# A factorization-machine tower: order of the opening work, idle TensorE passes, and the engine that folds three tiles' sums

## The edit

- Tables of 1,000 rows (100 partitions) are loaded in two transfers, of 96 and 4 partitions; those of 1,250 rows stay at 112 and 13. The queues and the order of loads on them stay as they were.
- The flags of units 4 and 5 are made by ScalarE as relu(1 - |id - index|). The units are picked in the order 0, 1, 2, 4, 3, 5.
- On VectorE the selections and the dense low part come ahead of the folding of the first filter; its low part and that of a dense weight come later.
- Idle passes: 20 short ones at the start, 18 behind the picks and 6 once 11 gathers have landed, in place of the 14. The first transposes no longer wait for the first filter.
- Two of the four early quarters of the second filter are split after the first squares; the first group's low part is made in two pieces.
- Tiles 0 to 2 are folded by GpSimd in groups 22, 24 and 26; the last tile's fold stays on VectorE.

```diff
-FOLD_AT = {4: 0, 11: 1, 12: 2, 14: 3}
+
+FOLD_AT, FOLD_GROUPS = {4: 0, 11: 1}, {22: 0, 24: 1, 26: 2}
 Z_LO_RING = 2
 FIRST_GATHERS = 12
-WARM_UPS, WARM_AFTER = 14, 11
+WARM_AFTER = 11
+
+WARM_START, WARM_MIDDLE, WARM_ROWS = 20, 18, 6
...
-SPREAD_PARTS, MAGIC = 112, 1.5 * 2 ** 23
-ACT_UNITS = (4, 5)
+SPREAD_PARTS, MAGIC = (96, 112), 1.5 * 2 ** 23
+
+ACT_UNITS, UNIT_ORDER = (4, 5), (0, 1, 2, 4, 3, 5)
...
-                cuts = (0, SPREAD_PARTS, parts) if parts > SPREAD_PARTS else (0, parts)
+                cuts = (0, max(c for c in SPREAD_PARTS if c < parts), parts)
...
+            def fold_tile(t, step):
+
+                s_t = (s1, s2)[step // 2]
+                out = (f1[:, t * P:(t + 1) * P], f2b[:, t, :])[step // 2]
+                if t or step:
+                    pool.wait_ge(mlp_fold, 4 * t + step)
+                if step == 0:
+                    pool.wait_ge(c1_free, GROUPS_TILE * (t + 1))
+                if step == 2:
+                    pool.wait_ge(final_steps, 2 * GROUPS_TILE * (t + 1))
+                if step % 2 == 0:
+                    nc.gpsimd.tensor_tensor(out=s_half[:, :], in0=s_t[:, t, 0:2 * P], in1=s_t[:, t, 2 * P:4 * P],
+                                            op=ALU.add).then_inc(mlp_fold, 1)
+                else:
+                    nc.gpsimd.tensor_tensor(out=out, in0=s_half[:, 0:P], in1=s_half[:, P:2 * P],
...
+                    if g in FOLD_GROUPS:
+                        fold_tile(FOLD_GROUPS[g], c)
...
-                if c == 0 and hq == 0:
+                if chunk == 0 and hq == 0:
+                    pe.wait_ge(lo_first, 1)
+                elif chunk == 1 and hq == 0:
+                    pe.wait_ge(lo_ready, 1)
...
+            pe.wait_ge(pick_steps, 1)
+            for _ in range(WARM_START):
+                nc.tensor.matmul(banks[2][:, 0:P], ident_r[:, :], ident_r[:, :], start=True, stop=True)
...
-            for u in range(len(UNITS)):
+            for u in UNIT_ORDER:
                 pe.wait_ge(table_in[u], 16 * len(table_loads(u)))
-                pe.wait_ge(flagged, HALVES * (u + 1))
+                if u in ACT_UNITS:
+                    pe.wait_ge(flagged_act, ACT_UNITS.index(u) + 1)
+                else:
+                    pe.wait_ge(flagged, HALVES * (u + 1))
...
+            def keep_warm(passes):
+
+                for _ in range(passes):
+                    nc.tensor.matmul(ps_dve[0][:, :], ident_r[:, :], pick[:, :, :].rearrange("p k n -> p (k n)"),
+                                     start=True, stop=True)
+
+            pe.wait_ge(picked, 1)
+            keep_warm(WARM_MIDDLE)
...
-            pe.wait_ge(w0_ready, 1)
-            pe.wait_ge(w0_split, 1)
+            pe.wait_ge(most_gathered, 16 * WARM_AFTER)
+            keep_warm(WARM_ROWS)
             pe.wait_ge(dense_ready, 1)
-            pe.wait_ge(wt1_d_steps, 2)
-            pe.wait_ge(picked, 1)
-            pe.wait_ge(most_gathered, 16 * WARM_AFTER)
-            def keep_warm(passes):
-
-                for _ in range(passes):
-                    nc.tensor.matmul(ps_dve[0][:, :], ident_r[:, :], pick[:, :, :].rearrange("p k n -> p (k n)"),
-                                     start=True, stop=True)
-
-            keep_warm(WARM_UPS)
             turn(0)
             keep_warm(3)
             for kq in range(KQ):
                 pair_sums(0, kq)
+            pe.wait_ge(w0_ready, 1)
             tail_layer1(0)
             keep_warm(2)
+            pe.wait_ge(w0_split, 1)
...
+            act.wait_ge(index_made, 3)
+            for n, u in enumerate(ACT_UNITS):
+                act.wait_ge(id_spread, u + 1)
+                for half in range(HALVES):
+                    at = half * UNIT * P
+                    nc.scalar.activation(unit_flags[u][:, at:at + UNIT * P], unit_banks[u][:, 0:UNIT * P], ACT.Abs,
+                                         bias=half_index_neg[:, half:half + 1]).then_inc(flag_steps, 1)
+                act.wait_ge(flag_steps, HALVES * (n + 1))
+                nc.scalar.activation(unit_flags[u], unit_flags[u], ACT.Relu, bias=1.0, scale=-1.0).then_inc(flagged_act, 1)
+            act.wait_ge(dense_in, 16 * DENSE_DMAS)
+            parts = dense_n[:, :, :].rearrange("p t (r f) -> p t r f", f=DENSE)
+            nc.scalar.activation(parts[:, :, 0:3:2, :], dense_sb[:, :, :].unsqueeze(2).to_broadcast([P, TILES, 2, DENSE]),
+                                 ACT.Copy).then_inc(dense_high, 1)
+            nc.scalar.activation(wt1_d_hi[:, :], wt1_d[:, :], ACT.Copy)
+            nc.scalar.activation(wt1_d_r[0:DENSE_LO_AT, :], wt1_d[0:DENSE_LO_AT, :], ACT.Copy).then_inc(wt1_d_high, 1)
...
             tail = slice(TAIL_AT, ROWS)
             act.wait_ge(w0_steps, 3)
             nc.scalar.activation(w0t_hi[tail, :], w0t[tail, :], ACT.Copy)
             nc.scalar.activation(w0t_r[TAIL_AT:TAIL_LO_AT, :], w0t[TAIL_AT:TAIL_LO_AT, :], ACT.Copy).then_inc(w0t_high, 1)
             act.wait_ge(w0_steps, 4)
             nc.scalar.activation(w0q[:, :, :], w0m[:, :, :], ACT.Copy, scale=0.5).then_inc(w0_halved, 1)
-            act.wait_ge(dense_in, 16 * DENSE_DMAS)
-            parts = dense_n[:, :, :].rearrange("p t (r f) -> p t r f", f=DENSE)
-            nc.scalar.activation(parts[:, :, 0:3:2, :], dense_sb[:, :, :].unsqueeze(2).to_broadcast([P, TILES, 2, DENSE]),
-                                 ACT.Copy).then_inc(dense_high, 1)
-            nc.scalar.activation(wt1_d_hi[:, :], wt1_d[:, :], ACT.Copy)
-            nc.scalar.activation(wt1_d_r[0:DENSE_LO_AT, :], wt1_d[0:DENSE_LO_AT, :], ACT.Copy).then_inc(wt1_d_steps, 1)
+            act.wait_ge(dense_turned, 1)
+            nc.scalar.activation(dense_t[:, :], banks[1][0:DENSE_ROWS, 0:BATCH], ACT.Copy).then_inc(dense_ready, 1)
...
-            for i in range(HIGHS_EARLY):
-                w1_high(i)
+            w1_high(0)
             evacuate(0)
-            for i in range(HIGHS_EARLY, HALF_PIECES):
-                w1_high(i)
+            w1_high(1)
             for kq in range(SQUARED_BY_DVE):
                 square(0, kq)
             x_high_part(1)
             tail_high_part(1)
+            for i in range(HIGHS_EARLY, HALF_PIECES):
+                w1_high(i)
             high_part(0)
...
+            dve.wait_ge(id_steps, 4)
+            for n, u in enumerate(UNIT_ORDER):
+                first, step = UNITS[u]
+                fields = slice(first, first + (UNIT - 1) * step + 1, step)
+                rows = unit_masked[n % 2][:, 0:UNIT * ROWS_HALF * DIM].rearrange("p (i s d) -> p i s d", i=UNIT, s=ROWS_HALF)
+                dve.wait_ge(candidates, n + 1)
+                if n >= 2:
+                    dve.wait_ge(picked, n - 1)
+                nc.vector.tensor_tensor(out=rows, in0=unit_candidates(u),
+                                        in1=row_mask[:, fields, :].unsqueeze(3).to_broadcast([P, UNIT, ROWS_HALF, DIM]),
+                                        op=ALU.mult).then_inc(masked, 1)
+                dve.wait_ge(masked, n + 1)
+                nc.vector.tensor_reduce(out=emb[:, 0, fields, :], in_=rows.rearrange("p i s d -> p i d s"),
+                                        axis=mybir.AxisListType.X, op=ALU.add).then_inc(picked, 1)
+            dve.wait_ge(dense_high, 1)
+            nc.vector.tensor_tensor(out=dense_n[:, :, DENSE:2 * DENSE], in0=dense_sb[:, :, :],
+                                    in1=dense_n[:, :, 0:DENSE].bitcast(f32), op=ALU.subtract).then_inc(dense_staged, 1)
             dve.wait_ge(w0_in, 16 * W0_DMAS)
...
-            dve.wait_ge(id_steps, 4)
-            for u in range(len(UNITS)):
-                first, step = UNITS[u]
-                fields = slice(first, first + (UNIT - 1) * step + 1, step)
-                rows = unit_masked[u % 2][:, 0:UNIT * ROWS_HALF * DIM].rearrange("p (i s d) -> p i s d", i=UNIT, s=ROWS_HALF)
-                dve.wait_ge(candidates, u + 1)
-                if u >= 2:
-                    dve.wait_ge(picked, u - 1)
-                nc.vector.tensor_tensor(out=rows, in0=unit_candidates(u),
-                                        in1=row_mask[:, fields, :].unsqueeze(3).to_broadcast([P, UNIT, ROWS_HALF, DIM]),
-                                        op=ALU.mult).then_inc(masked, 1)
-                dve.wait_ge(masked, u + 1)
-                nc.vector.tensor_reduce(out=emb[:, 0, fields, :], in_=rows.rearrange("p i s d -> p i d s"),
-                                        axis=mybir.AxisListType.X, op=ALU.add).then_inc(picked, 1)
             dve.wait_ge(diag_summed, 1)
             nc.vector.tensor_tensor(out=w0q[0:FIELDS, 0, :], in0=w0m[0:FIELDS, 0, :], in1=banks[2][0:FIELDS, 0:MAPS],
                                     op=ALU.subtract).then_inc(w0_steps, 1)
-            dve.wait_ge(dense_high, 1)
-            nc.vector.tensor_tensor(out=dense_n[:, :, DENSE:2 * DENSE], in0=dense_sb[:, :, :],
-                                    in1=dense_n[:, :, 0:DENSE].bitcast(f32), op=ALU.subtract).then_inc(dense_staged, 1)
-            dve.wait_ge(w0_high, 1)
```

(86 more changed lines are left out.)

## The program it belongs to

```python
e = jnp.stack([tbl_f[ids[:, f]] for f in range(32)], axis=1)        # 512 x 32 x 32
def cin(x0, filters):
    prev, outs = x0, []
    for W in filters:                                              # W[0]: 1024 x 128, then 4096 x 128
        z = jnp.einsum('bhd,bmd->bhmd', x0, prev)
        b, h, m, d = z.shape
        cur = jax.nn.relu(jnp.einsum('bpd,pn->bnd', z.reshape(b, h * m, d), W[0]))
        prev = cur
        outs.append(cur)
    return jnp.sum(jnp.concatenate(outs, axis=1), axis=-1)          # 512 x 256
h = jnp.concatenate([cin(e, (filter_0, filter_1)), dense_ctx], axis=1)
h = jnp.maximum(h @ W_top1 + b_top1, 0.0)
h = jnp.maximum(h @ W_top2 + b_top2, 0.0)
y = h @ W_top3
```

## Baseline

| | us |
|---|---|
| median of 3 runs | 915.59 (913.98 to 916.6) |
| the profiled execution | 913.69, span 911.8 |
| TensorE matmul busy | 886.2 (97%) |
| VectorE busy | 776.5 (85%) |
| ScalarE busy | 764.2 (84%) |
| GpSimd busy | 722.2 (79%) |
| mean granted TensorE clock | 0.996 |

### One profiled run, no edit

The page is one execution under the profiler, slowest core; times in us unless marked ns, Lnnn a source line. Parts: engine busy times, 40 slices in busy tenths (PEclk is TensorE's granted clock), DMA queues, the critical chain, the costliest instruction groups (busy, mean ns, idle before and its releaser), DMA issues.

```text
span 911.8 us, 14538 instructions
## 1 busy us (share of the span) xinstructions
PE 886.2 (97%) x3955; PEld 722.4 (79%) x3955; DVE 776.5 (85%) x2399; ACT 764.2 (84%) x2460; POOL 722.2 (79%) x592
## 2 busy tenths in 40 slices
PE   7589999999999999999999999999999999999998
PEld 7468888888888788888888788888888878888874
DVE  6768888888888988889888988888888998888882
ACT  1398998888989888898988889998988888998862
POOL 6568888888888888898988889887777777777670
PEclk9899999999999999999999999999999999999999
DMA  8200000000000000000000000000000000000000
GB/s 231 74 3 4 3 4 4 3 4 3 4 3 4 3 4 3 5 3 4 3 4 4 4 3 3 4 2 1 1 1 1 1 1 1 0 1 1 2 0 1
DMA packets 11129, 9.22 MB, mean 10 GB/s; under 512 B 4326, under 2 KB 9718, under 8 KB 11047
## 3 DMA queue, kind: packets, MB, share of 16 engines
q1 hardware_dynamic: 5489, 4.98, 2.0%
q0 software_dynamic: 3520, 1.81, 1.2%
q10 hardware_dynamic: 2038, 1.50, 0.6%
HBM read 8.28 MB, written 0.00 MB: 9 GB/s over the span
## 4 chain that ended last, share of the span: by engine, by line
PE 90%; DVE 5%; issue 1%; ACT 1%; DMA 1%; ACTq 1%
PE bank L383 24%; PE bank L387 24%; PE bank L384 24%; PE bank L363 3%; PE bank L374 3%; PE bank L375 3%; PE bank L377 3%; DVE sb_acc L876 2%; DMA sb_w0t_b<-w_b 1%; PE bank L355 1%; PE bank L457 1%; DVE sb_w0m L854 1%; PE bank L369 1%; PE bank L510 1%; PE bank L448 1%
## 5 line engine op out<-in xcount | busy, mean ns | idle before, releaser
L643 ACT ACTIVATE sb_prod<-bank,sb_emb 128x128 f32<-128x128 f32 x2048 | 576.9, 376 | 88.0 <-PE bank L387 84.4
L876 DVE SCALAR_TENSOR_TENSOR sb_acc<-bank,sb_emb,sb_acc 128x128 f32<-128x128 f32 x1792 | 503.1, 343 | 48.7 <-PE bank L387 48.6
L383 PE MATMUL bank<-sb_w_hi,sb_c_hi 128*128 128x512 f32 x1024 | 403.6, 394 | 2.4 <-DVE sb_acc L876 1.7
L387 PE MATMUL bank<-sb_w_hi,sb_c_lo 128*128 128x512 f32 x1024 | 399.6, 390 | 0.0
L384 PE MATMUL bank<-sb_w_lo,sb_c_hi 128*128 128x512 f32 x1024 | 399.3, 390 | 0.0
L282 POOL TENSOR_TENSOR sb_gpair<-sb_prod 128x1024 f32<-128x1024 f32 x128 | 307.9, 2406 | 111.5 <-ACT sb_prod L643 111.5
L383 PEld LDWEIGHTS bank<-sb_w_hi,sb_c_hi 128*128 128x128 f32 x1024 | 192.5, 188 | 43.8 <-DVE sb_acc L876 3.2
L387 PEld LDWEIGHTS bank<-sb_w_hi,sb_c_lo 128*128 128x128 f32 x1024 | 192.2, 188 | 41.7 <-DVE sb_c_lo L812 0.4
L384 PEld LDWEIGHTS bank<-sb_w_lo,sb_c_hi 128*128 128x128 f32 x1024 | 192.6, 188 | 40.0
L285 POOL TENSOR_TENSOR sb_gsum<-sb_gpair 128x512 f32<-128x512 f32 x128 | 176.1, 1376 | 10.0
L273 POOL DMA_INDIRECT sb_emb<-tbl,sb_ids x110 | 106.3, 966 | 22.4 <-issue 8.5
(11 more groups left out here) (116 smaller groups left out, 453.7 us busy)
## 6 DMA issues: line engine op xcount, KB each, us to landing
sb_emb<-tbl,sb_ids POOLq DMA_INDIRECT x110, 2.4
sb_prod<-tbl SPq DMA_DIRECT2D x9, 125.0 KB
sb_wt<-W_top SPq DMA_DIRECT2D x2, 512.0 KB, 6.9
sb_prod<-tbl SPq DMA_DIRECT2D x3, 140.0 KB
sb_gpair<-tbl ACTq DMA_DIRECT2D x3, 140.0 KB
sb_gfold<-tbl ACTq DMA_DIRECT2D x2, 140.0 KB
sb_w0m<-w_a ACTq DMA_DIRECT2D x1, 256.0 KB
sb_w0m_b<-w_b ACTq DMA_DIRECT2D x1, 256.0 KB
```

The source lines that it names most:

```text
L383: nc.tensor.matmul(bank[:, :], hi, w1_hi[:, cols], start=True, stop=False)
L387: nc.tensor.matmul(bank[:, :], lo, w1_hi[:, cols], start=False, stop=True).then_inc(full, 1)
L643: last_product = nc.scalar.activation(prod[:, k % PROD_RING, cols], bank[:, cols], ACT.Copy, scale=emb[:, t, h, d0 + c:d0 + c + 1])
L876: nc.vector.scalar_tensor_tensor(out=so_far, in0=bank[:, j * MAPS:(j + 1) * MAPS], scalar=emb[:, t, h, d:d + 1], in1=before, op0=ALU.mult, ...
```

## Expected

TensorE was taken to set the pace from the first group, behind an opening chained through VectorE. Transposes 8.4 us earlier, perhaps 0.5 us from a lighter chain, some taken back: 8.6 us less, 907.0 us (903.8 to 910.8, 8 of 10 cases).

## Timing with the edit

Change in run time: -1.3%.

The changed kernel takes 902.83 us (902.16 to 903.55, 4 runs) against 914.96 us before: 12.1 us less, a ratio of 0.9866 (95% interval 0.9848 to 0.9883). The spans of the two profiled executions, 911.8 and 900.4 us, differ by 11.4 us; the two traces are compared on those. The medians differ by more, and the granted TensorE clock goes with it. Of fourteen further runs of the kernel before, three had the profiled execution's mean granted clock of 0.996 and took 913.86 to 914.14 us; seven at 0.993 took 915.73 to 916.87. All four runs of the changed kernel had 1.0.

The account below looks back on a forecast made before the run.

Parts of the forecast that it names:

- the folds: Tiles' folds taken from VectorE: worth 1.7 us at the very most, as TensorE's first matmuls waited 2.4 us; counted as nothing.
- The opening: Chain through VectorE before the first transposes: they start near 28 instead of 36.4, 8.4 us less; 8.6 us in sum.
- The spread of the ids: TensorE's 18 spreading passes, which ended at 9.05 before: they end near 11.5 us behind the 20 new passes.
- the price of the 20 starting passes: Twenty new TensorE passes at the start, 0.228 us each: about 4.6 us from about 2.3.
- The selections: On VectorE, waiting for flags and tables alone: begin near 12.5, take 9.5 us, end near 22, 6.9 us earlier.
- The six microseconds from the last selection to the first transposes: Filter folded, halved, corrected and rounded across three engines behind the selections: about 6 us, an estimate.
- the selections' place ahead of the filter: On VectorE the selections no longer wait for the filter's DMA, which let it go at 17.75; they end 6.9 us earlier.
- The lighter chain from the transposes to the first product: From the first transposes to the first product: may give 0.5 us more; later low parts take some back.
- TensorE sets the pace from the first group on: From the first group on, every microsecond by which that group starts earlier reaches the kernel's end.

## Review

### Why the prediction was wrong

It forecast 907.0 us (903.8 to 910.8) and the kernel took 902.83: the right direction, a gain of about seven tenths of the measured one, and the range missed by 1 us.

**The main cause of the outcome** is two stalls that are gone. By the traces 5.1 us come from the folds of three tiles' sums, which left VectorE, and 6.3 us from the opening, of which some 4 us are 14 idle passes of TensorE (matmuls whose results nothing uses) that had stood between the last wait and the first transposes. With the folds alone put back on VectorE the kernel took 908.07 us, 5.2 us more. With those passes alone moved into an earlier wait, the kernel before took 910.95 us, 4.0 us less by the medians and 2.6 us by the profiled spans, which had the same mean granted clock (0.996). Some of the win is given back there, as the clock stood at 0.50 during the first layer's work; in the changed kernel, whose other passes fill its waits, it stayed at 1.00.

**The step that failed: the folds.** The prediction held that taking the folds from VectorE is worth 1.7 us at the very most, and counted nothing. It read that bound from the one group of matmuls that waits for VectorE's accumulator. The same stall also reached TensorE through the low parts of the next group's squares (waits of 4.0 us before and 2.3 after). And each of the six waits that are gone, three of either kind, cost 0.84 us by the starts of the matmuls, where the profile's waits show 0.57. So the groups with a fold lasted 27.82 us instead of 26.13, 3 x 1.70 = 5.1 us in all. The cause is a collision with GpSimd. VectorE's second addition in each half of a fold, of two SBUF operands, took 1.46 to 2.41 us while GpSimd was adding, and ended 0.14 to 0.16 us after GpSimd's each of seven times; it took 0.29 us with GpSimd idle. With the folds on VectorE as reductions of one operand, 1.03 to 1.09 us each wherever they fell, the kernel took 902.35 us, so VectorE did not lack the room. The durations point at the second operand: a reduction that began in the middle of a GpSimd addition took 1.07 us, as elsewhere, and an addition of two operands at such a place 1.20 us instead of 0.42. The reductions no longer stood where the long additions had, so what a new place alone would have saved was not measured. The Trainium skill states such a collision in "SBUF — State Buffer", section "Who interferes with whom": a VectorE instruction with two SBUF inputs contends with a GpSimd instruction that reads SBUF, the one issued first keeps the shared ports to its end, and on trn2 a tensor_reduce never contends. Both kinds of row here agree, the held additions and the reductions of even length. A VectorE operation whose time is several times that of its equals is where to look for it, since the profile books this waiting as busy time.

**The opening: the chain was right, the gain stood on the wrong link.** The forecast was 8.6 us, the trace has 6.3. Its steps:

- The spread of the ids (TensorE's 18 matmuls ahead of the flags) was put near 11.5 us by the price of the 20 starting passes, and ended at 11.48. That these passes lie on the path was right: without them the kernel took 900.74 us.
- The selections were to begin near 12.5 and end near 22; they ran from 14.90 to 24.89. The sum left out the picking matmuls of the first unit, which stand between flags and selection: 12 of them took from 11.29 to about 14.9. This is the mis-sized term, 2.4 us. The selections also lasted 10.0 us instead of 9.5.
- The six microseconds from the last selection to the first transposes, given as an estimate, measured 5.9 (24.89 to 30.78).
- The credit was put on the selections' place ahead of the filter. With the filter's folding back ahead of them the kernel took 902.76 us, no different. The selections ended 1.73 us later there and the rows were split 0.86 us later, no more than two openings without an edit differ, for the work that stands in front of the selections in one order stands behind them in the other. That run had the 18 idle passes of the changed kernel ahead of sums that the filter's folding needs, and VectorE waited 1.98 us for them, so the order was not measured by itself. The passes that no longer stand on the path carry the gain: before, the rows were split at 32.05 and the transposes started at 36.23, and after it is 30.64 and 30.78. Of the 5.45 us between the two starts, 4.0 are the passes and 1.4 the earlier rows. The passes took 4.80 us there, as the granted clock had fallen to 0.50 while TensorE idled ahead of them; the same 14 took 3.47 us in the earlier wait, at 1.00.
- The lighter chain from the transposes to the first product was put at 0.5 us and gave 0.64 (8.98 to 8.34 us).

**What held:** TensorE sets the pace from the first group on. A group lasts 26.12 us before and after, wherever no fold ends, so all that the opening won reached the end. The errors partly cancelled: 2.3 us too much for the opening, 5.1 us too little for the folds.

**Left open:** which of the lesser edits gave the 1.4 us of the earlier rows. The flags on ScalarE, the order of the units and the later splits of the second filter were not undone alone. The even transfers were undone alone and made no measurable difference (902.92 us), but the first transposes start at either about 30.7 or about 31.6 us from one profile to another without any edit of the opening, which hides a difference of that size.

### What to carry to other kernels

Compare each VectorE operation's duration with its size before calling an engine merely busy: a short addition that lasts as long as the GpSimd operation beside it is likely a stall. Here one operand from SBUF at other places, or another engine, took it away. Price a stall by the pace of the bottleneck engine (the spacing of a marker that comes once in a group), not by the waits of one kind of matmul. In an opening, list everything in program order between the last wait and the first useful matmul; an idle pass belongs into a wait ahead of it, and a pass that delays a needed one costs time even if it comes first. Look at the granted clock behind the passes too: with all 14 in one wait it was down to 0.50 when the first rows were transposed, with 18 and 6 in two waits it was 1.00.

### What the runs showed of the hardware

The picking matmuls, with no wait between them, ran at two rates under one granted clock. TensorE in stretches of 1 us of the changed kernel (busy time, matmuls, granted clock, DMA share, GB/s):

```profile
11.30:12.30 1.00, 1.00 (x5) 1.00 1.10 281
...
16.30:17.30 1.00, 1.00 (x10) 1.00 1.06 241
```

Five matmuls in a microsecond became ten, while the record says 1.00 for both. The first 36 of them took 6.96 us here and 7.84 us with the folds on VectorE again, a run with the same opening; that is the 0.9 us between the two starts of the transposes. Without the starting passes they took 7.97 us. The change of rate came at 15.1 us here and at 16.9 us with the folds on VectorE; what sets it was not settled.
